# Keeping ten instead of eight of thirteen score items in SBUF in a windowed-transformer kernel's full attention

## The edit

Ten items are kept in SBUF instead of eight, and three are scored a second time instead of five. The buffer for kept items grows from 12 to 15 slots, and that for exponentials of rescored items shrinks from three to two. Two of the ten (slots 3 and 7) are copied from PSUM by VectorE in one operation each; ScalarE copies the other eight. The first kept item starts the running maximum without an operation on VectorE: the second one takes its maximum against the first one's copy in SBUF, so ScalarE copies the first in one operation and no longer hands its halves over. The kept items are renumbered, `PAIR_OF` giving the pair of key tiles of each, so that items with the varying bias are spread over the order. Weighted sums of items 7, 8, 9 and 12 are done in the next tile's turn (7 and 12 before), and ScalarE takes the exponentials of item 9 there. The schedule of all engines is set anew, with 16 scored items for each query tile in the three bank pairs instead of 18.

```diff
@@ -936,10 +937,11 @@
                 return part.enter_context(nc.sbuf_tensor(name, shape, dt))
+            KEPT_SLOTS = 15
             kno_late = psb("kno_late", [128, 2, N])
             qp = psb("qp", [128, 3, HALF])
             vst = psb("vst", [128, VT, C])
-            store, pexp = psb("store", [128, 12, 2, HALF]), psb("pexp", [128, 3, 2, HALF])
+            store, pexp = psb("store", [128, KEPT_SLOTS, 2, HALF]), psb("pexp", [128, 2, 2, HALF])
             biasT = psb("biasT", [128, BIASED])
             running, joined, spread = psb("running", [128, 2, HALF]), psb("joined", [128, HALF]), psb("spread", [128, HALF])
             least, wide = psb("least", [TP, 4]), normed[:, 0].rearrange("t w c -> t (w c)").rearrange("t (x k) -> t x k", x=4)
@@ -1092,10 +1094,13 @@
             O, X = bank[7], bank[6]
             UNITS = B * QT
-            STORED, AGAIN, PARTS = 8, 5, 13
-            AHEAD_ORDER = (0, 8, 1, 2, 9, 3, 10, 4, 5, 6, 7, 11, 12)
-            WEIGHTED_ORDER = (8, 0, 1, 2, 3, 9, 4, 5, 10, 6, 11, 7, 12)
-            SCORE_ORDER = (0, 8, 1, 2, -8, 9, 3, -9, 10, 4, -10, 5, 6, -11, 7, 11, -12, 12)
+            STORED, AGAIN, PARTS = 10, 3, 13
+            BY_VECTOR = (3, 7)
+            BY_SCALAR = tuple(k for k in range(STORED) if k not in BY_VECTOR)
+            AHEAD_ORDER = (0, 1, 2, 3, 4, 10, 5, 11, 6, 7, 8, 9, 12)
+            WEIGHTED_ORDER = (10, 0, 1, 2, 11, 3, 4, 5, 6, 7, 8, 9, 12)
+            SCORE_ORDER = (0, 1, 2, 3, -10, 4, 10, -11, 5, 11, 6, 7, -12, 8, 9, 12)
+            PAIR_OF = (0, 8, 1, 9, 2, 4, 3, 5, 6, 7, 10, 11, 12)
             def late_keys(q):
...
+            def maxima_by(U, k):
+
+                return (PARTS - 1) * U + AHEAD_ORDER.index(k)
...
+            def handed(U, k):
+
+                return (len(BY_SCALAR) - 1) * U + BY_SCALAR.index(k)
+
+            def two_banks(U, place):
+
+                bank_pair = (len(SCORE_ORDER) * (U + 1) + place) % 3
+                return ps[:, 2 * bank_pair:2 * bank_pair + 2]
             def held(U, place):
                 while True:
...
@@ -1129,11 +1151,20 @@
             def kept(U, k):
-                return store[:, (STORED * U + k) % 12]
-
...
-            def again_at(k):
-
-                return pexp[:, {8: 0, 9: 1, 10: 2, 11: 0, 12: 1}[k]]
+                return store[:, (STORED * U + k) % KEPT_SLOTS]
+
+            def slot_freed_by(U, k):
+
+                last = STORED * U + k - KEPT_SLOTS
+                return weighted_by(last // STORED, last % STORED) if last >= 0 else 0
+
+            def again_count(U, k):
+
+                return AGAIN * U + k - STORED + 1
+
+            def again_at(U, k):
+
+                return pexp[:, again_count(U, k) % 2]
             def new_image(U):
...
@@ -1156,18 +1187,21 @@
                     def free_banks(U, place):
                         before = held(U, place)
                         if before and before[1] < 0:
-                            e.wait_ge(on["attn_exponentials"].sem, on["attn_exponentials"].at(AGAIN * before[0] - before[1] - 7))
+                            e.wait_ge(on["attn_exponentials"].sem, on["attn_exponentials"].at(again_count(before[0], -before[1])))
                         elif before:
-                            e.wait_ge(on["maxima_running"].sem, on["maxima_running"].at(scored_ahead(before[0] + 1, before[1])))
-                            if before[1] < STORED:
-                                e.wait_ge(on["scores_stored"].sem, on["scores_stored"].at(STORED * (before[0] + 1) + before[1] + 1))
-
...
                     def weighted(U, k):
                         b, n = U // QT, HALF // 2
-                        if k == 8:
+                        if k == STORED:
                             e.wait_ge(on["attn_evacuated"].sem, on["attn_evacuated"].at(U))
                             if U == 0:
                                 e.wait_ge(on["side_taken"].sem, on["side_taken"].at(6))
-                        if new_image(U) and k in (8, 0, 4, 12):
-                            e.wait_ge(on["side_taken"].sem, on["side_taken"].at(side(U, {8: "v2", 0: "v0", 4: "v1", 12: "v3"}[k]) + 1))
+                        if new_image(U) and k in (10, 0, 5, 12):
+                            e.wait_ge(on["side_taken"].sem, on["side_taken"].at(side(U, {10: "v2", 0: "v0", 5: "v1", 12: "v3"}[k]) + 1))
                         if k < STORED:
                             e.wait_ge(on["stored_exponentials"].sem, on["stored_exponentials"].at(STORED * U + k + 1))
                             E = kept(U, k)
                         else:
-                            e.wait_ge(on["attn_exponentials"].sem, on["attn_exponentials"].at(AGAIN * U + k - 7))
-                            E = again_at(k)
+                            e.wait_ge(on["attn_exponentials"].sem, on["attn_exponentials"].at(again_count(U, k)))
+                            E = again_at(U, k)
                         for half in range(2):
                             if k < 12:
-                                last = e.matmul(O[C * half:C * half + C, 0:HALF], vst[:, 2 * k + half], E[:, half],
-                                                start=k == 8, stop=False)
+                                last = e.matmul(O[C * half:C * half + C, 0:HALF], vst[:, 2 * PAIR_OF[k] + half], E[:, half],
+                                                start=k == STORED, stop=False)
                             else:
                                 last = e.matmul(O[C * half:C * half + C, n * half:n * half + n], vst[:, VT - 1],
...
                     for U in range(UNITS):
                         ahead(U + 1, 0, 0)
-                        ahead(U + 1, 8, 1)
-                        ahead(U + 1, 1, 2)
+                        ahead(U + 1, 1, 1)
                         spread_maxima(U)
                         if U:
                             weighted(U - 1, 7)
-                            weighted(U - 1, 12)
+                            weighted(U - 1, 8)
+                        ahead(U + 1, 2, 2)
                         if new_image(U):
                             value_side(U // QT, 2, side(U, "v2"), X)
-                        ahead(U + 1, 2, 3)
-                        again(U, 8, 4)
-                        ahead(U + 1, 9, 5)
+                        ahead(U + 1, 3, 3)
+                        again(U, 10, 4)
                         if new_image(U):
                             value_side(U // QT, 0, side(U, "v0"), X)
-                        weighted(U, 8)
-                        ahead(U + 1, 3, 6)
-                        again(U, 9, 7)
-                        ahead(U + 1, 10, 8)
+                        if U:
+                            weighted(U - 1, 9)
+                            weighted(U - 1, 12)
+                        ahead(U + 1, 4, 5)
+                        ahead(U + 1, 10, 6)
+                        again(U, 11, 7)
                         if U + 2 < UNITS:
                             query_side(U + 2, side(U, "queries"), X)
+                        weighted(U, 10)
                         weighted(U, 0)
-                        weighted(U, 1)
+                        ahead(U + 1, 5, 8)
                         if new_image(U):
                             value_side(U // QT, 1, side(U, "v1"), X)
-                        ahead(U + 1, 4, 9)
-                        again(U, 10, 10)
-                        ahead(U + 1, 5, 11)
+                        ahead(U + 1, 11, 9)
+                        weighted(U, 1)
                         weighted(U, 2)
-                        weighted(U, 3)
+                        weighted(U, 11)
+                        ahead(U + 1, 6, 10)
+                        ahead(U + 1, 7, 11)
+                        again(U, 12, 12)
                         if new_image(U):
                             value_side(U // QT, 3, side(U, "v3"), X)
-                        ahead(U + 1, 6, 12)
-                        again(U, 11, 13)
-                        ahead(U + 1, 7, 14)
-                        weighted(U, 9)
+                        weighted(U, 3)
                         weighted(U, 4)
+                        ahead(U + 1, 8, 13)
+                        ahead(U + 1, 9, 14)
+                        ahead(U + 1, 12, 15)
                         weighted(U, 5)
-                        ahead(U + 1, 11, 15)
-                        again(U, 12, 16)
-                        ahead(U + 1, 12, 17)
-                        weighted(U, 10)
                         weighted(U, 6)
-                        weighted(U, 11)
                         turn_maxima(U + 1)
-                    weighted(UNITS - 1, 7)
-                    weighted(UNITS - 1, 12)
+                    for k in (7, 8, 9, 12):
+                        weighted(UNITS - 1, k)
                 @block.gpsimd
...
@@ -1315,7 +1348,10 @@
                     for U in range(UNITS):
                         e.wait_ge(on["maxima_spread"].sem, on["maxima_spread"].at(U + 1))
```

(171 more changed lines are left out.)

30 lines of the change are left out of this document (19 added, 11 removed).

## The computation

```python
B, N, C = x.shape          # 4, 3136, 64
h = _layernorm(x, ln1_g, ln1_b)
qkv = h @ qkv_w + qkv_b
q, k, v = jnp.split(qkv, 3, axis=-1)
coords = jnp.arange(N)
rel_idx = coords[None, :] - coords[:, None] + (N - 1)
rel_bias = bias_table[rel_idx]
attn = jnp.einsum('bnc,bmc->bnm', q, k) + rel_bias
attn = jax.nn.softmax(attn, axis=-1) * scale
out = jnp.einsum('bnm,bmc->bnc', attn, v)
out = out @ proj_w + proj_b
out = _layernorm(out, ln2_g, ln2_b)
...
h = h + _L0_attn_ref(_layernorm(h, axis=-1), ...)
```

## The kernel as it stood

| what | value |
| --- | --- |
| median of three runs | 2407.26 us (2405.42 to 2408.92) |
| profiled execution, its own time | 2413.52 us |
| span of its instructions | 2411.7 us |
| TensorE matmuls (PE) busy | 2020.0 us, 84% |
| VectorE (DVE) busy | 1703.2 us, 71% |
| ScalarE (ACT) busy | 1399.3 us, 58% |
| GpSimd (POOL) busy | 1312.6 us, 54% |
| mean granted TensorE clock | 0.931 of full speed |

### Profiler output for the unedited kernel

The page is one execution under the profiler, slowest core; times in us unless marked ns, Lnnn a source line. Parts: engine busy times, 40 slices in busy tenths (PEclk is TensorE's granted clock), DMA queues, the critical chain, the costliest instruction groups (busy, mean ns, idle before and its releaser), DMA issues. The chain is left out here.

```text
span 2411.7 us, 43972 instructions
## 1 busy us (share of the span) xinstructions
PE 2020.0 (84%) x15732; PEld 971.5 (40%) x15732; DVE 1703.2 (71%) x3403; ACT 1399.3 (58%) x2323; POOL 1312.6 (54%) x678
## 2 busy tenths in 40 slices
PE   3249999987489996796699899989989997899997
PEld 0034555533345553343333343334334333444443
DVE  4568999965779997776656666666666664677874
ACT  1146676755456764466466566666666655565664
POOL 4746666623466665423455555555545655365655
PEclk9999999989589997897699899999999998899999
DMA  1000000000000000000200000000000000000000
GB/s 26 4 0 2 0 0 0 0 4 5 0 2 0 0 0 0 5 1 14 54 1 1 1 1 1 1 1 1 1 1 1 1 1 14 1 13 9 13 9 16
DMA packets 8629, 12.07 MB, mean 5 GB/s; under 512 B 4071, under 2 KB 6172, under 8 KB 8252
## 3 DMA queue, kind: packets, MB, share of 16 engines
q1 hardware_dynamic: 8508, 10.48, 1.7%
HBM read 4.05 MB, written 3.21 MB: 3 GB/s over the span
## 5 line engine op out<-in xcount | busy, mean ns | idle before, releaser
L1319 POOL TENSOR_TENSOR store<-store,spread 128x896 f32<-128x896 f32 x224 | 459.2, 2087 | 376.2 <-ACT spread L1354 363.4
L547 POOL TENSOR_TENSOR kbd<-ksb,heads 64x3136 f32<-64x3136 f32 x70 | 387.5, 5535 | 224.1 <-ACT ksb L634 224.1
L1416 DVE TENSOR_TENSOR running<-bank,running 128x448 f32<-128x448 f32 x392 | 235.5, 622 | 137.8 <-PE bank L1170 85.0
L246 POOL TENSOR_TENSOR stat<-stat,neghalf 112x8 f32<-112x8 f32 x98 | 164.3, 1676 | 251.3 <-DVE stat L227 247.2
L1332 ACT COPY store<-bank 128x448 f32<-128x448 f32 x224 | 121.3, 542 | 214.7 <-PE bank L1170 152.6
L584 PE MATMUL bank<-kbd,qwin 113*64 113x392 f32 x1072 | 227.5, 530 | 0.5
L1170 PE MATMUL bank<-qp,kno 64*128 64x448 f32 x896 | 209.6, 587 | 14.8 <-ACT store L1334 9.4
L1170 PE MATMUL bank<-qp,kno_late 64*128 64x448 f32 x896 | 204.8, 576 | 11.1 <-ACT store L1334 7.2
L693 DVE TENSOR_REDUCE mx<-bank 128x8 f32<-128x392 f32 x268 | 149.9, 559 | 85.0 <-PE bank L584 84.6
L1338 ACT ACTIVATE store<-store 128x896 f32<-128x896 f32 x224 | 206.8, 971 | 3.8 <-POOL store L1319 3.8
L1235 PE MATMUL bank<-store,vst 128*64 128x448 f32 x896 | 196.9, 549 | 1.0 <-ACT store L1338 0.8
(11 more groups left out here) (187 smaller groups left out, 3827.0 us busy)
## 6 DMA issues: line engine op xcount, KB each, us to landing
out<-xr SPq DMA_DIRECT2D x28, 112.0 KB
kno<-kno SPq DMA_DIRECT2D x2, 784.0 KB, 7.3
kno_late<-kno_late SPq DMA_DIRECT2D x2, 784.0 KB, 7.2
px<-in_x SPq DMA_DIRECT2D x4, 196.0 KB
ew<-in_ew SPq DMA_DIRECT2D x3, 256.0 KB, 3.7
biasT<-in_ext SPq DMA_DIRECT2D x1, 704.0 KB
qwin<-in_ident SPq DMA_DIRECT2D x32, 9.4 KB
w<-in_w SPq DMA_DIRECT2D x6, 64.0 KB, 2.2
```

The source lines that it names most:

```text
L246: e.tensor_tensor(stat[:, 1, :], stat[:, 2, :], neghalf[:], ALU.pow).then_inc(on["rstd_ready"].sem, 1)
L547: e.tensor_tensor(kbd[0:C, k], ksb[:, :, 0:WN].unsqueeze(2).broadcast_to([C, NW, NH, WN]), heads[:].unsqueeze(1).unsqueeze(3).broadcast_to ...
L1319: e.tensor_tensor(kept(U, k), kept(U, k), spread[:].unsqueeze(1).broadcast_to([128, 2, HALF]), ALU.add).then_inc(on["stored_shifted"].sem, 1)
L1416: last = e.tensor_tensor(running[:, half], M[:, half, 0:HALF], running[:, half], ALU.max)
```

## On the chip

New time over old: 0.9868, so faster.

The changed kernel takes 2375.95 us (median of four runs, 2372.53 to 2379.31), against 2408.09 us (four runs, 2405.42 to 2409.62): a ratio of 0.9868, with a 95% interval of 0.9849 to 0.9886. That is 32 us or 1.3% faster; 2371 us had been forecast, between 2343 and 2406. The two profiled executions lie 41 us apart (2413.52 and 2372.53 us): the one before is above all four of its kernel's other times, the one after is the lowest of its kernel's. So the size of the whole is taken from medians, and the traces tell where the time lies.

The account below looks back on a forecast made before the run. TensorE was taken to set the pace in the attention: 46 us saved on scorings less 11 us of new waiting is 35 us saved, giving 2371 us, 8 times in 10 between 2343 and 2406.

Parts of the forecast that it names:

- two scorings fewer on TensorE: In each of 28 query tiles of the attention, two rescored items fewer save TensorE 1.64 us, 46 us in all.
- new waiting: Fuller engines in a shorter turn with the same three bank pairs: 0.4 us of added waiting per tile, 11 us in all.
- the rotation of bank pairs: In each tile, a copy followed by a maximum on VectorE holds one of three bank pairs over 2 us.
- None becomes the limit: GpSimd, VectorE and ScalarE fit into about 27.8 us per tile: GpSimd 20.9 us, VectorE 0.9 more on 19 to 20.
- The way to the other side: VectorE stalls bank rotation 2 us or more per tile, TensorE's clock falls more often: about 2425 us; slower had chance 0.17.
- VectorE's copies: In each tile VectorE gains two copies, estimated at the 1.09 us of a maximum of the same size.

## Afterwards

### Why the prediction was right in its time, and where its steps failed

**What made the kernel faster.** The prediction put the gain down to two scorings fewer on TensorE in each of 28 tiles, estimated at 0.82 us each, 46 us. That was the cause: with the two scorings put back on TensorE, and every other engine left as the change has it, the kernel took 2415.9 us, 40 us more than the changed kernel's 2376.0 and 0.2% more than before. The term was somewhat over-sized: it measured 0.71 us for each scoring, and 0.75 in a plain tile (one with no bias additions), part of the whole being time at the low clock.

**What was lost again.** The prediction took off 11 us for new waiting, 0.4 us in each tile. TensorE's idle time in the stretch from 1400 to 1800 us went from 30.5 us in 13.6 tiles to 37.1 us in 14.1, 2.23 to 2.63 us in a tile: the size was right. The reason given for it was mostly wrong, so that the size is in part luck. It was to come from the rotation of bank pairs, held over 2 us by a copy and a maximum on VectorE. Such a hold does stop TensorE in the two tiles of an image with the most bias additions, 0.85 us in each (the copy and the maximum run from 1519.92 to 1522.00 us, and TensorE scores again at 1522.06), but that is 3.4 of the 37.1 us, less than the 7.0 us that TensorE waited for bank pairs before. 26.9 of the 37.1 are a pause that was not foreseen, ahead of turning the maxima round.

**The step that failed.** "None becomes the limit" was read from busy shares: VectorE had been estimated at 20 to 21 us in a tile of 27.8. Its share did stay at 71 to 74%, but a share does not show a chain. After the change a plain tile of 26.9 us is a closed chain, one whose end is the beginning of the next tile's. TensorE scores the items ahead, and pauses for no more than 0.11 us in between. VectorE takes the last maxima and joins them, and TensorE, with only two weighted sums left, stands still for 1.9 us until it can turn them round. Then it goes on with the next items. A second way runs through the same turn and is nearly as long: VectorE reduces and widens the turned maxima, TensorE spreads them, ScalarE copies them out and VectorE lowers the queries, and only then can TensorE score the next item a second time. Three runs show which work lies on these ways:

- Half a microsecond less on VectorE's last maximum made the plain tile 0.46 us shorter, and the kernel 23.5 us faster, at 2352.4 us.
- One of TensorE's weighted sums, moved from behind the turning into its pause ahead of it, left the plain tile at 26.9 us. The pause shrank by 0.75 us, and a new wait of 0.34 us came up for the lowered queries: the second way.
- Two scorings more on TensorE, the first of them just behind the lowering of the queries, made the plain tile 1.5 us longer, and the pause at the turning stayed at 1.9 us.

So TensorE's work between the lowered queries and the last item counts, VectorE's at the end counts, and the sum that was moved around the turning does not. The change removed work of the first kind: TensorE is busy 26.5 us in a plain tile before and 24.9 after. Its idle time went from 1.59 us (1.39 of it for ScalarE's exponentials of the first rescored item) to 2.03 (1.92 of it at the turning). That is why a plain tile fell by 1.17 us and not by 1.6.

**Three effects that the sum had no term for, and that partly cancel.** In the two traces, which lie 41 us apart, the 27 turns from the first reduction of the maxima to the last became 47.4 us shorter, of which a plain tile's 1.17 us in each would make 32. That the whole still came out near the forecast is in part luck, as the three offset each other.

- The two tiles of an image with the most bias additions gained more, 3.8 and 3.5 us in the image read here. In the first of them TensorE was idle 3.4 us before and 3.5 after, and busy 29.4 us before and 25.5 after, 3.8 less, where a plain tile's busy time fell by 1.6. The other 2.2 us go with the clock: its mean over these eight tiles was 0.90 in seven and 0.95 in one before, and 1.00 in all eight after. Before, TensorE paused 0.72 and 1.40 us within 4 us there, and then met the low clock; after, the two pauses are 0.50 and 0.85. Which part of the change keeps the clock up was not isolated, and stays open. Scoring the biased items close together again gave 2379.1 us, and giving the first item's maximum back its operations gave 2379.5 us; neither differs from the change by more than its interval.
- The pause at the turning is followed by a stretch at the low clock in some tiles: eight records of scores took 3.1 instead of 1.8 us, and the tile 28.6 instead of 26.9. Three such tiles cost 4.9 us in the trace. With the weighted sum moved into the pause they were gone from the trace, and the kernel took 2367.4 us, 8.6 us less.
- The last query tile lost. With no next tile to score beside it, its end is set by GpSimd's additions, 2.1 us each and now ten instead of eight, and by the exponentials and sums behind them: its sums ended 25.4 us behind the last reduction, where it had been 21.3. These 4.1 us are paid once.

**The way to the other side.** The prediction feared 2 us of stalls in each tile and more time at the low clock. A pause of 1.9 us came, at the turning and not in the bank rotation; as pauses of 1.59 us went, a plain tile's idle time grew by 0.44 us only. The low clock became rarer: 9 of the 27 turns had a mean granted clock below 1.00 before, and 4 after.

**VectorE's copies** were priced like a maximum of the same size, 1.09 us; they took 1.08. The Trainium skill's page "VectorE: DVE Perf Modes", section "Why PSUM operands drop a tier", says that an operand in PSUM holds an fp32 operation to the plain rate. The trace agrees: the copy of 128x896 from PSUM took 1081 ns and the maximum of that size 1086 ns.

### What to carry to other kernels

When work is taken off the busiest engine of a loop that passes through several engines, ask what is the longest closed chain through all of them, and what that engine still has to do while the chain runs elsewhere: here TensorE ended with 1.9 us of nothing to do in each tile, and no busy share showed that ahead. A pause that appears on the busiest engine isn't necessarily cured by filling it: filled with 0.8 us of sums it left the plain tile at 26.9 us, while 0.5 us taken from VectorE's operations that the pause waits for shortened the tile by as much. Price the last turn of the loop by itself: an engine with slack in every other turn, here GpSimd, can set its length. To tell what a many-part change gained from, put the removed work back alone.

### What the runs showed of the hardware

A pause of 1.9 us on TensorE, in a stretch where it is 88 to 94% busy, was followed in some tiles by a granted clock of 0.64 over 4 us and in others, with the same pause, by 1.00: 4 of 27 turns averaged a clock below 1.00. With the pause at 1.2 us one turn of 27 did, the first, and the tile of the trace that had met the low clock ran at 1.00. In the kernel before, pauses of 0.72 and 1.40 us within 4 us were followed by a granted clock of 0.66 over the 10 us from 1540 us. There one item's four records of scores took 1.77 us, which take 1.02 at the full clock.
